# Rounding constant taken off by ScalarE in a copy, gated products moved from VectorE to GpSimd, and new orders for the four engines

## The chip, the cores and the metric

The kernel runs on one core of one Trainium2 chip. Its time is the device time of one execution in microseconds. The engines that compute are TensorE (PE in the profile, with its weight loads as PEld), VectorE (DVE), ScalarE (ACT) and GpSimd (POOL). SP issues most of the DMAs. Each engine works through its own queue in order; between engines there are only semaphores.

## The reference

The input x has the shape [4, 256, 128], the context [4, 64, 128]. Eight residual blocks follow each other, each on a layer norm of x. The two blocks which the change touches directly are the second and the last:

```python
x = x + xattn0(layernorm(x), ctx)      # 16 heads of 64, over 64 keys
x = x + bitlinear(gelu(bitlinear(layernorm(x), w1, b1)), w2, b2)
x = x + xattn1(layernorm(x), ctx)      # 16 heads of 8
x = x + ffn1(layernorm(x))             # int8 weights and low-rank parts, 128 -> 512 -> 128
x = x + xattn2(layernorm(x), ctx)      # one head
x = x + switch_attention(layernorm(x)) # 8 heads of 64 over 256 rows, 5 experts for values and outputs
x = x + xattn3(layernorm(x), ctx)      # 16 heads of 8, rotary
x = x + moe(layernorm(x))              # 8 experts, 128 -> 352 -> 128, the best 2 of each row count

# bitlinear(x, w, b)
xn = x * rsqrt(mean(x*x) + 1e-5)
scale = 127 / max(|xn|)                # of each row
xq = clip(round(xn * scale), -128, 127) / scale
wq = clip(round(w * s), -1, 1) / s     # s = 1 / mean|w|
return xq @ wq.T + b

# moe: every expert is computed for every row
h = silu(x @ gate_w[e].T) * (x @ up_w[e].T)
y = sum over e of w_te[:, e] * (h @ down_w[e].T)
```

## The kernel before, in words

**Batches.** The four batches of x (256 rows, two tiles of 128) run through all eight blocks independently. Each batch n has two of the eight PSUM banks (`ps`), which serve every product of that batch in turn. So inside a batch almost everything is a chain: TensorE fills the banks, ScalarE or VectorE reads them, TensorE may write again. Speed comes from having four chains under way. A preparation, P (weights folded for the first attention, ternary and int8 weights), runs as a fifth stream at the start.

**Stages.** The code of each engine has four stages for a batch: `s1` (attention 0 and the bitlinear block), `s2` (attention 1, ffn1, attention 2), `s3` (the switch attention), `s4` (attention 3, router, experts). They are generators, each `yield` ending a piece.

**Orders written out by hand.** The table `ORDER` has a string for each engine. `weave` takes one character after another and lets that stream (P, 0, 1, 2 or 3) issue its next piece. So the queue of each engine is fixed; an instruction whose semaphore is late holds up all that stands behind it, whichever batch it belongs to.

**The bitlinear block.** `rms_quant` (line 978) multiplies by the row's scale and adds ROUND = 12582912, which rounds to an integer in float32 (line 997, two tiles). One more VectorE instruction (line 999) takes ROUND off again and writes bf16. TensorE turns that (lines 1408 and 1418, bf16 transposes: two for the 128-wide operand, eight for the 512-wide one), ScalarE copies the turned values out of PSUM in bf16, and TensorE multiplies by ternary weights.

**The experts.** Each expert's 352 hidden columns are three units (128, 128, 96), so a batch has 24 units. A unit is one "up" piece of TensorE (line 1583): gate product and up product for 256 rows, side by side in one bank. ScalarE writes silu of the gate half to SBUF (line 706). VectorE multiplies that with the up half in PSUM and writes h to one of six buffers `HT` (line 1206); with this the bank is free. After three units a "down" piece (line 1596, twelve matmul instructions) multiplies h by the down weights. The down piece of expert e-1 stands one unit late, behind the first up piece of expert e. ScalarE weighs the result (`yw`, line 698), GpSimd adds it to x (line 514). An up piece may start when the piece two before it has left its bank (`slot_free`): before, that was when VectorE had done its h.

**GpSimd** also has the small steps of the norms (lines 417, 418), the value mixing of the switch attention (`vmix`, lines 484 to 494) and some more. It has no access to PSUM in this kernel's use: everything that it reads and writes is in SBUF.

Of the kernel before, what the change touches and what calls it, by code (L numbers as in the profile page):

```python
# [17 lines left out]
P = 128  # L18
# [5 lines left out]
FF = 512  # L24
# [33 lines left out]
    "pool": ("0032321P1P0P010001P111302303032210220110300000000102010011132211111120311122223122231203222223230303"  # L58
            "33123033333031001131200211123222122333233333"),
    "act": ("1P0PP2PPPPPPPPP0PPPP00PP0PPPPP0P1PPPP113PPP001101001031203030323022001213103000011121132001000233310"  # L60
            "1012110220020022130211102332131101231021223200101321233133220212102021212210230203230301130332321320"
            "3210030032013130010031003002102301030021111111003110121210100012121310023100231101021002212121303212"
            "311322113222212322223222122332233121232233223323333233333233323333333333333"),
    "dve": ("21P0PPPPPPPPP0P0P33P213P01PPP000PPPPPPPPPPP2P10P01P0100P1001PP10010P10P1P1PP101130233321221303030233"
            "1312232203330201213001002222001210230131112012211303231020120002212020301023202101231131330311201303"
            "2110321000032203020201003102212031002111121201130131013001311033320101202320110321231212122211232232"
            "3222232212332133223232333333233233333333333"),
    "pe": ("103PPPPPPPPPPPPP0PPPP0PPPP2P0PPPP00PPPP1PPPPPP1P00PP1PPPP000P1PP1P110000P1P1100330121102312030333200"
            "0102022313310010001122112333010131020322301100120212120021302031202121320232113131202103233122000001"
            "0313221312203023201210020121210112133202020033031103013321213102031000223220320130130001103120013012"  # L70
            "2001310110202012133131231130101101210010120312233012102031201300212223121130122311213213322322123232"
            "122322232323223122133223232323333233332333323333333333333"),
# [14 lines left out]
           ("xT6", 1), ("exp3", 2), ("probsT3", 2), ("valuesT3", 1), ("headsT3", 1), ("xT7", 1), ("r_exp", 2), ("silu", UNITS)]  # L87
ACT_SIDE = [("unitsT", 4), ("yw", 2 * E3)]
POOL_SIDE = [("sum", E3)]
DVE_OUT = [("var0", 2), ("xh0", 2), ("shift0", 2), ("norm0", 2), ("var1", 2), ("xh1", 2), ("quant1", 1), ("hid", 2),  # L90
           ("var_h", 2), ("quant2", 1), ("x1", 2),
# [3 lines left out]
           ("var6", 2), ("xh6", 2), ("q3", 1), ("shift3", 2), ("heads3", 2), ("x4", 1), ("var7", 2), ("xh7", 2), ("r_neg", 1),  # L95
           ("h", UNITS)]
DVE_SIDE = [("wte", 1)]
POOL_OUT = [("rs0", 2), ("xb0", 1), ("rs1", 2), ("rms1", 4), ("xb1", 1), ("rms2", 4), ("rs2", 2), ("xb2", 1), ("rs3", 2),
            ("xb3", 1), ("rs4", 2), ("rs5", 2), ("vmix", 16), ("rs6", 2), ("rs7", 2)]
# [21 lines left out]
def build(nc, x, wa, cols, rows, wb, wc, wd, lora, we, wo2, ctxn, gateup, down, const, mask0, mask1, mask2, out):  # L121
    ctx = ExitStack()
    with ctx:
# [25 lines left out]
        mhalf = sb("mhalf", [P, TILES])  # L149

# [12 lines left out]
        class Slot:  # L163


            def __init__(self, k):
# [7 lines left out]
                if k == 0:  # L174
                    self.E1 = sb("E1", [P, TILES, NC8 * P])
                    self.qbf, self.qTbf = (sb(name, [P, TILES, FF], BF16) for name in ("qbf", "qTbf"))
# [218 lines left out]
        def _(pool):  # L395
            pool.dma_start(m0w, mask0).then_inc(ld_m0, 16)
            pool.memset(KVbd[:, NC8 // 2:NC8, :, :], 0.0).then_inc(memsets, 1)
            pool.memset(mhalf[:, :], -0.5).then_inc(memsets, 1)
            pool.memset(ones_bf[:, :], 1.0).then_inc(memsets, 1)
# [5 lines left out]
            pool.wait_ge(memsets, 6)  # L405
# [91 lines left out]
            def s4(n):  # L497
# [8 lines left out]
                for kind, u in SLOTS:  # L506
                    if kind == "up":
                        continue
# [10 lines left out]
        def _(act):  # L519
# [67 lines left out]
            def s1(n):  # L587
# [13 lines left out]
                copy(qTbf[:, :, :], w.both.bitcast(BF16)[:, :, 0:FF]).then_inc(*act_out.mark(n, "quantT2"))  # L601

            def s2(n):
                w = batches[n]
# [1094 lines left out]
```

## Time and profile before

| | us |
|---|---|
| median of three runs (494.08, 494.16, 497.39) | 494.16 |
| the profiled execution | 497.42 |
| its span, first to last instruction | 495.4 |
| TensorE busy, of the span | 427.7 (86%) |
| VectorE busy | 353.1 (71%) |
| ScalarE busy | 259.0 (52%) |
| GpSimd busy | 173.0 (35%) |
| mean granted TensorE clock | 0.927 |

The profiled execution took 3.26 us more than the median. Its span leaves out 2.0 us around the first and the last instruction. The batches are staggered: batch 0 comes to its experts at about 314 us of the span, the last down piece of batch 3 ends at 491.7 us. The loads and the preparation fill the first 57 us and end at some 90 us.

### The profile page before, as it was taken

To read this page: it belongs to the slowest core of one execution; us is meant where nothing else is said; L and a number is where in the kernel's file an instruction comes from. 1 tells how busy PE (TensorE), PEld (TensorE's weight loads), DVE (VectorE), ACT (ScalarE), POOL (GpSimd) and SP (SyncE) were. 2 spreads that over 40 slices of the span, in tenths; PEclk is the share of its full clock that TensorE was granted. 3 is DMA by queue.
4 is the path that set the end of the run, shared out by engine and by line. 5 is a ranking of instruction groups with operands and counts; after the bars stand their busy time and mean duration, and the time that the engine had idled before them with its cause. 6 is when DMAs were issued, how large, how long until landed. Compare 5 with 4: busy or idle time off the path is not lost.

```text
span 495.4 us, 7581 instructions
## 1 busy us (share of the span) xinstructions
PE 427.7 (86%) x2708; PEld 321.8 (65%) x2708; DVE 353.1 (71%) x857; ACT 259.0 (52%) x554; POOL 173.0 (35%) x231
## 2 busy tenths in 40 slices
PE   5998885778765898997699778999899999999997
PEld 4586673226644665675475555677768888888885
DVE  4896888999898768847948876887778557344231
ACT  3226241145366358685645725788736448445443
POOL 5500214102433338879045505625710210121211
PEclk9979977689998599999769968999999999999999
DMA  8700000180000000000000000000000000000000
GB/s 301 262 1 1 0 2 1 59 292 0 1 1 1 0 1 0 2 1 2 0 0 1 1 1 1 2 1 1 1 0 1 2 1 11 1 2 11 1 11 12
DMA packets 7828, 12.29 MB, mean 25 GB/s; under 512 B 640, under 2 KB 6208, under 8 KB 7664
## 3 DMA queue, kind: packets, MB, share of 16 engines
q1 hardware_dynamic: 7696, 11.75, 7.1%
q8 instruction: 22, 0.36, 0.3%
q14 instruction: 14, 0.11, 0.1%
q0 software_dynamic: 96, 0.07, 0.1%
HBM read 11.29 MB, written 0.52 MB: 24 GB/s over the span
## 4 chain that ended last, share of the span: by engine, by line
PE 62%; DVE 24%; ACT 7%; issue 5%; DMA 1%; POOL 1%; POOLq 0%; DVEq 0%
PE ps L1583 16%; PE ps L1596 8%; DVE prod L1133 3%; PE ps L1509 3%; PE ps L1538 3%; PE ps L1522 2%; DVE mx L938 2%; PE ps L1339 2%; DVE prod L1138 2%; PE ps L1237 2%; PE ps L1258 2%; PE ps L1617 2%; PE ps L1503 2%; PE ps L1472 2%; PE ps L1400 1%
## 5 line engine op out<-in xcount | busy, mean ns | idle before, releaser
L1583 PE MATMUL ps<-XT,gu_sb 128*128 128x256 f32 (+1 forms) x384 | 93.9, 385 | 0.6 <-DVE MV L1206 0.5
L1206 DVE TENSOR_TENSOR MV<-MV,ps 128x256 f32<-128x256 f32 (+1 forms) x96 | 37.4, 415 | 55.8 <-ACT MV L706 55.7
L1583 PEld LDWEIGHTS ps<-XT,gu_sb 128*128 128x128 f32 (+1 forms) x384 | 65.0, 181 | 16.8 <-DVE MV L1206 3.6
L521 ACT ACTIVATE MV<-ps 128x1024 f32<-128x1024 f32 (+3 forms) x50 | 35.1, 714 | 39.2 <-PE ps L1553 8.2
L706 ACT ACTIVATE MV<-ps 128x256 f32<-128x256 f32 (+1 forms) x96 | 34.1, 382 | 39.0 <-PE ps L1583 37.0
L417 POOL TENSOR_SCALAR ve<-mv 128x2 f32<-128x2 f32 x32 | 7.1, 222 | 133.1 <-DVE mv L918 133.0
L1596 PE MATMUL ps<-dn_sb,MV 128*128 128x128 f32 (+1 forms) x384 | 49.0, 277 | 2.9 <-DVE MV L1206 2.9
L1596 PEld LDWEIGHTS ps<-dn_sb,MV 128*128 128x128 f32 (+1 forms) x384 | 46.6, 191 | 7.2 <-DVE MV L1206 5.0
L484 POOL TENSOR_TENSOR prod<-XG,wv 128x1280 f32<-128x1280 f32 x16 | 38.1, 2378 | 19.9 <-DVE wv L1106 18.7
L521 ACT ACTIVATE EF<-ps 128x1024 f32<-128x1024 f32 (+2 forms) x24 | 23.3, 970 | 27.7 <-PE ps L1408 8.9
L514 POOL TENSOR_TENSOR xall<-xall,XH 128x256 f32<-128x256 f32 x16 | 11.5, 725 | 68.1 <-ACT XH L698 68.0
L938 DVE TENSOR_REDUCE mx<-ps 128x16 f32<-128x1024 f32 x24 | 29.2, 1219 | 7.2 <-PE ps L1617 5.0
L661 ACT ACTIVATE EF<-ps,nmf 128x256 f32<-128x256 f32 x64 | 29.4, 474 | 9.3 <-DVE nmf L1115 9.1
L514 POOL TENSOR_TENSOR xall<-xall,XB 128x256 f32<-128x256 f32 x16 | 11.5, 725 | 57.2 <-ACT XB L698 57.0
L926 DVE TENSOR_SCALAR XH<-xall,mv,rs 128x128 f32<-128x128 f32 x64 | 24.9, 430 | 8.9 <-POOL rs L418 8.9
L521 ACT ACTIVATE XT<-ps 128x256 f32<-128x256 f32 x36 | 13.7, 381 | 33.0 <-PE ps L1326 24.4
L1133 DVE TENSOR_TENSOR prod<-ps,mo 128x1280 f32<-128x1280 f32 x16 | 23.8, 1485 | 3.8 <-PE ps L1547 3.4
L1115 DVE TENSOR_REDUCE nmf<-ps 128x4 f32<-128x1024 f32 x16 | 19.5, 1218 | 5.9 <-PE ps L1522 5.9
L418 POOL TENSOR_TENSOR rs<-ve,mhalf 128x2 f32<-128x2 f32 x32 | 22.7, 710 | 2.7
L1528 PE MATMUL ps<-const_sb,EF 128*128 128x128 f32 x128 | 17.7, 283 | 5.0 <-ACT EF L661 5.0
L1387 PE MATMUL ps<-MV,XT 128*128 128x512 f32 x32 | 18.8, 717 | 3.6 <-DVE E L946 2.1
L1522 PE MATMUL ps<-KF,MV 64*128 64x256 f32 x128 | 18.2, 402 | 4.2 <-ACT EF L521 2.8
(269 smaller groups left out, 960.4 us busy)
## 6 DMA issues: line engine op xcount, KB each, us to landing
gu_sb<-in_gateup SPq DMA_DIRECT2D x1, 2816.0 KB, 10.4
gu_sb<-in_wa SPq DMA_DIRECT2D x3, 512.0 KB, 8.2
dn_sb<-in_down SPq DMA_DIRECT2D x2, 512.0 KB, 12.4
we_sb<-in_we SPq DMA_DIRECT2D x1, 716.0 KB, 12.4
gu_sb<-in_wa SPq DMA_DIRECT2D x1, 640.0 KB, 4.5
wc_sb<-in_wc SPq DMA_DIRECT2D x1, 640.0 KB, 10.6
rows_sb<-in_rows SPq DMA_DIRECT2D x1, 576.0 KB, 7.5
xall<-in_x SPq DMA_DIRECT2D x1, 512.0 KB, 6.5
```

The costliest lines, as they stand in the source:

```text
L484: tiny(n, "vmix", lambda: pool.tensor_tensor(pr, t.XG[:, s, 0:XV].rearrange("p (e k) -> p e k", e=E2X).unsqueeze(2).to_broadcast([P, E2X, ...
L514: pool.tensor_tensor(w.X, w.X, w.Y[u % 2][:, :, :], ALU.add).then_inc(*pool_side.mark(n, "sum"))
L521: return act.activation(out_ap, in_ap, ACT.Copy)
L661: act.activation(t.EF[:, s, h, :], w.banks[r][:, j * S:(j + 1) * S], ACT.Exp, bias=t.nmf[:, s, h:h + 1], accum_out=t.smf[:, s, h:h + 1]).t ...
L706: act.activation(w.SG[u % 2][0:m, :], slot_bank(n, "up", u)[0:m, 0:256], ACT.Silu).then_inc(*act_out.mark(n, "silu"))
L926: dve.tensor_scalar(w.XH[:, s, :], w.X[:, s, :], w.mv[:, s, 0:1], w.rs[:, s:s + 1], ALU.subtract, ALU.mult).then_inc(*dve_out.mark(n, f"xh ...
L938: c.step(dve.tensor_reduce(w.mx[:, s, :], sc, X_AXIS, ALU.max))
L1133: c.step(dve.tensor_tensor(po, w.banks[s][:, 256 * half:256 * half + 256].rearrange("p (h k) -> p h k", k=DH2).unsqueeze(2).to_broadcast([ ...
L1206: dve.tensor_tensor(w.HT[u % 6][0:m, :], w.SG[u % 2][0:m, :], slot_bank(n, "up", u)[0:m, 256:512], ALU.mult).then_inc(*dve_out.mark(n, "h"))
L1522: pe.matmul(w.banks[r][:, j * S:(j + 1) * S], w.QF[rows_r, 2 * g + j, s * P:(s + 1) * P], t.KF[rows_r, 2 * g + j, :], start=True, stop=Tru ...
L1583: mm = pe.matmul(slot_bank(n, "up", u)[0:m, 256 * k:256 * k + 256], gu_sb[:, k, e * I3 + i0:e * I3 + i0 + m], batches[n].XT[:, :, :].rearr ...
L1596: mm = pe.matmul(slot_bank(n, "down", e)[:, s * D:(s + 1) * D], batches[n].HT[u % 6][0:m, s * P:(s + 1) * P], dn_sb[0:m, e, c, :], start=( ...
```

## The change

Three things are changed together.

1. Rounding. The VectorE instruction that took ROUND off is gone. The values with ROUND still in them stay in float32, TensorE turns them in float32, and ScalarE, in the copy out of PSUM that it had to do anyway, adds a bias of -ROUND (a new [128, 1] constant, set by one more memset on GpSimd) and writes bf16. The buffer `qbf` is gone; the mark `quant1` and `quant2` now comes twice, once from each tile.
2. Experts. ScalarE does two instructions for each unit, silu of the gate half and a copy of the up half into `HT`. GpSimd multiplies the two in place in SBUF. TensorE's `slot_free` now waits for ScalarE's copy, its down pieces for GpSimd. ScalarE gains the wait for an earlier down piece (`y`) which protects the six buffers.
3. `ORDER` has new strings for all four engines. Those of TensorE and ScalarE have as many pieces as before (457 and 375), that of GpSimd has 240 instead of 144, that of VectorE 247 instead of 343.

```diff
-           ... ("r_exp", 2), ("silu", UNITS)]
+           ... ("r_exp", 2), ("silu", 2 * UNITS)]
+            pool.memset(unround[:, :], -ROUND).then_inc(memsets, 1)
-            pool.wait_ge(memsets, 6)
+            pool.wait_ge(memsets, 7)
 # gpsimd, s4
                     if kind == "up":
-                        continue
+                        m = CHUNKS[u % 3][1]
+                        yield
+                        pool.wait_ge(*act_out.at(n, "silu", 2 * u + 2))
+                        pool.tensor_tensor(w.HT[u % 6][0:m, :], w.HT[u % 6][0:m, :], w.SG[u % 2][0:m, :],
+                                           ALU.mult).then_inc(*pool_out.mark(n, "h"))
 # scalar, s1 (and the same for quantT2)
-                copy(qTbf[:, :, 0:P], w.both.bitcast(BF16)[:, :, 0:P]).then_inc(*act_out.mark(n, "quantT1"))
+                act.activation(qTbf[:, :, 0:P], w.both[:, :, 0:P], ACT.Identity, bias=unround[:, 0:1]).then_inc(*act_out.mark(n, "quantT1"))
 # scalar, s4
                     if u >= 2:
-                        act.wait_ge(*dve_out.at(n, "h", u - 1))
+                        act.wait_ge(*pool_out.at(n, "h", u - 1))
                     act.activation(w.SG[u % 2][0:m, :], slot_bank(n, "up", u)[0:m, 0:256],
                                    ACT.Silu).then_inc(*act_out.mark(n, "silu"))
+                    if u >= 4 and u % 3 == 1:
+                        act.wait_ge(*pe_side.at(n, "y", u // 3))
+                    copy(w.HT[u % 6][0:m, :], slot_bank(n, "up", u)[0:m, 256:512]).then_inc(*act_out.mark(n, "silu"))
 # vector, rms_quant
                 for s in range(TILES):
-                    c.step(dve.tensor_scalar(E1[:, s, 0:width], src[:, s, :], s1[:, s:s + 1], ROUND, ALU.mult, ALU.add))
-                c.settle()
-                dve.tensor_scalar(w.slot.qbf[:, :, 0:width], E1[:, :, 0:width], ROUND, None,
-                                  ALU.subtract).then_inc(*dve_out.mark(n, mark))
+                    dve.tensor_scalar(E1[:, s, 0:width], src[:, s, :], s1[:, s:s + 1], ROUND, ALU.mult,
+                                      ALU.add).then_inc(*dve_out.mark(n, mark))
 # vector, s4
                     if kind == "up":
-                        m = CHUNKS[u % 3][1]
-                        yield
-                        dve.wait_ge(*act_out.at(n, "silu", u + 1))
-                        if u >= 4 and u % 3 == 1:
-                            dve.wait_ge(*pe_side.at(n, "y", u // 3))
-                        dve.tensor_tensor(w.HT[u % 6][0:m, :], w.SG[u % 2][0:m, :], slot_bank(n, "up", u)[0:m, 256:512],
-                                          ALU.mult).then_inc(*dve_out.mark(n, "h"))
 # tensor, s1 (and the same for quantT2)
-                    mm = pe.transpose(w.banks[s].bitcast(BF16)[:, 0:P], qbf[:, s, 0:P], ident_bf[:, :])
+                    mm = pe.transpose(w.banks[s][:, 0:P], E1[:, s, 0:P], ident)
 # tensor, slot_free and down_product
-                    pe.wait_ge(*dve_out.at(n, "h", k + 1))
+                    pe.wait_ge(*act_out.at(n, "silu", 2 * k + 2))
-                    pe.wait_ge(*dve_out.at(n, "h", u + 1))
+                    pe.wait_ge(*pool_out.at(n, "h", u + 1))
```

What the new strings do can be read by giving each character its piece. Of TensorE's pieces, 268 stood ahead of batch 0's first up piece; now 280 do. The twelve new ones are, of batch 3, two score pieces and three turning pieces of the switch attention (`units1`, `units2`, `unitsT0` to `unitsT2`), and of batch 1, all of attention 3 behind its scores (the two turning pieces of the probabilities, the two value pieces, `attn3`, `headsT3`, `proj3`). None has left. Of VectorE's pieces, 203 stood ahead of batch 0's router maximum (`r_neg`); now 209 do: three maxima of batch 3's switch attention, and of batch 1 the second softmax piece, the head norms and the sum with the next statistics. Batches 0 and 1 now do their experts interleaved, and batches 2 and 3 behind them likewise: the first up piece of batch 2 is number 385 in TensorE's string, it was 368, that of batch 3 is 409, it was 411.

ScalarE's functions need tables (the profile shows a table load where the function changes to another set). Going through ScalarE's strings with exp and tanh as one set, gelu as one and silu as one, the set changes 30 times before, which is the number of table loads in the trace, and 18 times in the new order.

## Rows read from the trace of the kernel before

**Rows 1.** The page: busy time by engine; then the chain that ended last, by engine.

```profile
PE 427.7 (86%) x2708; PEld 321.8 (65%) x2708; DVE 353.1 (71%) x857; ACT 259.0 (52%) x554; POOL 173.0 (35%) x231
PE 62%; DVE 24%; ACT 7%; issue 5%; DMA 1%; POOL 1%; POOLq 0%; DVEq 0%
```

**Rows 2.** Stretches, their length: PE, PEld, DVE, ACT, POOL busy us; PEclk, DMA.

```profile
57.00:150.00 93.00, 68.54 (x406) 45.62 (x405) 84.14 (x206) 35.89 (x46) 22.44 (x47) 0.87 0.15 47
150.00:313.00 163.00, 135.21 (x860) 96.54 (x860) 122.34 (x277) 95.31 (x214) 86.76 (x93) 0.87 0.00 1
235.00:247.00 12.00, 6.99 (x35) 4.81 (x36) 11.52 (x16) 7.65 (x19) 1.36 (x1) 0.79 0.00 1
313.00:376.00 63.00, 59.01 (x406) 44.43 (x403) 50.41 (x115) 45.07 (x100) 26.37 (x28) 1.00 0.01 1
376.00:489.00 113.00, 112.64 (x748) 96.19 (x747) 53.79 (x159) 60.76 (x156) 20.69 (x32) 1.00 0.02 4
```

**Rows 3.** Instructions in order: start us, us; around 61, 76 and 147 us.

```profile
61.49 0.29 DVE L999 TENSOR_SCALAR qbf<-E 128x256 bf16<-128x256 f32 x1
...
75.86 0.69 DVE L999 TENSOR_SCALAR qbf<-E 128x1024 bf16<-128x1024 f32 x1
76.61 0.62 PE L1418 MATMUL ps<-ident_bf,qbf 128*128 128x128 bf16 x8 [0.71 <-DVE qbf L999]
77.27 1.02 ACT L521 ACTIVATE qTbf<-ps 128x1024 bf16<-128x1024 bf16 x1 [5.32 <-PE ps L1418]
...
146.72 1.07 PE L1339 MATMUL ps<-const_sb,MV 128*128 128x128 f32 x8 [0.41 <-ACT MV L560]
147.82 1.02 ACT L521 ACTIVATE MV<-ps 128x1024 f32<-128x1024 f32 x1 [0.30 <-PE ps L1339]
```

**Rows 4.** Groups by line (forms together): busy, mean ns | idle before, releaser.

```profile
L1206 DVE TENSOR_TENSOR MV<-MV,ps 128x256 f32<-128x256 f32 (+1 forms) x96 | 37.4, 415 | 55.8 <-ACT MV L706 55.7
L706 ACT ACTIVATE MV<-ps 128x256 f32<-128x256 f32 (+1 forms) x96 | 34.1, 382 | 39.0 <-PE ps L1583 37.0
L514 POOL TENSOR_TENSOR xall<-xall,XB 128x256 f32<-128x256 f32 x16 | 11.5, 725 | 57.2 <-ACT XB L698 57.0
L706 ACT ACT_TABLE_LOAD x9 | 11.5, 1283 | 0.2
L1596 PE MATMUL ps<-dn_sb,MV 128*128 128x128 f32 (+1 forms) x384 | 49.0, 277 | 2.9 <-DVE MV L1206 2.9
L1115 DVE TENSOR_REDUCE nmf<-ps 128x4 f32<-128x1024 f32 x16 | 19.5, 1218 | 5.9 <-PE ps L1522 5.9
```

**Rows 5.** Line 1206 alone in a stretch: VectorE busy us; PEclk, DMA.

```profile
313.00:376.00 63.00, 8.76 (x22) 1.00 0.01 1
```

**Rows 6.** The chain, in order of time: start us, us, what.

```profile
314.14 1.92 PE ps L1583 x8
...
317.94 1.03 PE ps L1528 x8
...
321.88 1.11 PE ps L1522 x8
```

**Rows 7.** Instructions in order, 274 to 282 us: VectorE and GpSimd side by side.

```profile
275.46 0.73 POOL L492 TENSOR_TENSOR prod<-prod 128x256 f32<-128x256 f32 x1
275.58 1.29 DVE L1138 TENSOR_TENSOR prod<-prod 128x640 f32<-128x640 f32 x1
276.26 1.19 POOL L494 TENSOR_TENSOR MV<-prod 128x256 f32<-128x256 f32 x1
...
281.48 0.82 DVE L1138 TENSOR_TENSOR prod<-prod 128x640 f32<-128x640 f32 x1
```

**Rows 8.** The last unit and the last down piece.

```profile
490.02 1.66 PE L1596 MATMUL ps<-dn_sb,MV 128*128 128x128 f32 x12
490.08 0.38 ACT L706 ACTIVATE MV<-ps 96x256 f32<-96x256 f32 x1 [0.57 <-PE ps L1583]
490.50 0.42 DVE L1206 TENSOR_TENSOR MV<-MV,ps 96x256 f32<-96x256 f32 x1 [0.53 <-ACT MV L706]
```

More of the change, by code:

```diff
@@ L57 @@
 ORDER = {
[L58 to L72, printed above, removed]
+    "pool": ("0302P3P211P001000111130210303201132202001030000000110110111121132132310023112P1332323323230222231320"
+            "0202311201133001101112010010011000011010001210010030100311131100111001211122202222322222222223232333"
+            "2233322233333233233323323233223333333323"),
@@ new lines @@
+    "act": ("PPPPPPP2PPPP00PPP1P0P003PPP01PPPPPPPPP1P110P0P100110301021030130301223111212031001000230121111000302"
+            "2030010201211100233102201011031331231202310130222221313333120120222013333222221103300332321023213013"
+            "2013213121030030012001131101012031101101311010010000121210001000112001010113002220332110211012111332"
+            "312232322022322222222232233233223233233233223323333323322333233232333333323"),
+    "dve": ("PPPPPPPPP100P03PPP12P230PPP0003PP1PPPPPPPPPP21P0110010P0P0P01P1001P011P01P1PP01130131332122123030302"
+            "1322103201320320200103331222320010111210230311102103223103002102321020202320131133013032212113321131"
+            "20300213101123012232233323222223333322322233333"),
@@ new lines @@
+    "pe": ("1PPPPPPPPPPPPPP00PPPP0PPPP0PP0PP0P1PPPPPPPPPP1P001P1P00PP01PPPP1100PP0P30111003301111030222013001102"
+            "3133121201102233010011003220102111130032302020102210332011200211332010310131230122212332303100030120"
+            "2223213133302120212101012013303223220121103330321213120312030310021321113101023000310011100122221310"
+            "1021131301331103011000101020102200110100321020120101120300321323022311211212310123232223323222323222"
+            "222232233322323322323323332323323323332332332332333333323"),
@@ L86 @@
            ("xT5", 1), ("gate", 1), ("tanh", 1), ("qf", 1), ("kf", 1), ("unit_exp", 2 * H2), ("oT", 1), ("mixT", 1),
-           ("xT6", 1), ("exp3", 2), ("probsT3", 2), ("valuesT3", 1), ("headsT3", 1), ("xT7", 1), ("r_exp", 2), ("silu", UNITS)]
+           ("xT6", 1), ("exp3", 2), ("probsT3", 2), ("valuesT3", 1), ("headsT3", 1), ("xT7", 1), ("r_exp", 2), ("silu", 2 * UNITS)]
 ACT_SIDE = [("unitsT", 4), ("yw", 2 * E3)]
 POOL_SIDE = [("sum", E3)]
-DVE_OUT = [("var0", 2), ("xh0", 2), ("shift0", 2), ("norm0", 2), ("var1", 2), ("xh1", 2), ("quant1", 1), ("hid", 2),
-           ("var_h", 2), ("quant2", 1), ("x1", 2),
+DVE_OUT = [("var0", 2), ("xh0", 2), ("shift0", 2), ("norm0", 2), ("var1", 2), ("xh1", 2), ("quant1", 2), ("hid", 2),
+           ("var_h", 2), ("quant2", 2), ("x1", 2),
            ("var2", 2), ("xh2", 2), ("shift1", 2), ("heads1", 2), ("var3", 2), ("xh3", 2), ("var4", 2), ("xh4", 2),
@@ L149, in build @@
         mhalf = sb("mhalf", [P, TILES])
+        unround = sb("unround", [P, 1])
         MV = sb("MV", [P, 2, B, NC8 * P])
@@ L175, in __init__ @@
                     self.E1 = sb("E1", [P, TILES, NC8 * P])
-                    self.qbf, self.qTbf = (sb(name, [P, TILES, FF], BF16) for name in ("qbf", "qTbf"))
+                    self.qTbf = sb("qTbf", [P, TILES, FF], BF16)
                 else:
@@ L600, in s1 @@
                 act.wait_ge(*pe_out.at(n, "quantT2"))
-                copy(qTbf[:, :, :], w.both.bitcast(BF16)[:, :, 0:FF]).then_inc(*act_out.mark(n, "quantT2"))
+                act.activation(qTbf[:, :, :], w.both, ACT.Identity, bias=unround[:, 0:1]).then_inc(*act_out.mark(n, "quantT2"))
             def s2(n):
@@ L876, in prep @@
                         ternary_weights()
-                dve.wait_ge(memsets, 6)
+                dve.wait_ge(memsets, 7)
                 for v in Vbd[1:]:
```

16 lines of the change are left out of this document (7 added, 9 removed).

## The prediction

> **What bounds the kernel now.** I read the page's busy times first, then the chain, then a table of stretches. TensorE is busy 427.7 of 495.4 us and has 62% of the chain; VectorE has 24% of the chain, ScalarE 7% [rows 1]. The stretches say when [rows 2]. From 57 to 150 us VectorE is busy 84.1 of 93 us and TensorE 68.5: VectorE bounds. From 150 to 313 us neither is full (TensorE 135.2, VectorE 122.3 of 163 us): these are chains inside batches, now and then a VectorE knot such as 235 to 247 us, where VectorE has 11.5 of 12 us and TensorE idles for 5. From 313 to 376 us TensorE is busy 59.0 of 63, from 376 to 489 us 112.6 of 113: TensorE alone sets the end, at its full granted clock (1.00), where it was 0.87 from 57 to 313 us. So whatever the change does for VectorE after 376 us is worth nothing, and the room is before: TensorE idles (93 - 68.5) + (163 - 135.2) + (63 - 59.0) = 56 us between 57 and 376 us.
>
> The sum is made against the profiled execution (497.42 us, span 495.4) and the same difference is taken off the median of the runs, 494.16, which stands 3.26 lower.
>
> **1. The subtractions are gone.** Eight VectorE instructions, one of each size per batch; the sizes cost 0.29 and 0.69 us in batch 0 [rows 3]. Four of each make 3.9 us, with a settling wait each some 4.4. They lie in the stretch where VectorE bounds, or just behind it. On the path fully: -4.4; if only one of four pairs is: -1. I take -3, as 84 of 93 us there are VectorE's.
>
> **2. Turning in float32.** Eight bf16 transposes take 0.62 us, eight float32 ones 1.07 [rows 3]: +0.45 for the 512-wide operand of each batch, 1.8 in all, and little for the 128-wide one. They lie between VectorE and ScalarE inside one batch, where another batch can cover them: 0 to +2, I take +1. ScalarE's copy of 1024 elements costs 1.02 us in bf16 and 1.02 in float32 [rows 3], so reading float32 costs nothing. The added memset and the higher memset counts fall in the start, where the loads are still awaited: 0, and 0.2 if not.
>
> **3. VectorE's 96 products are gone.** 37.4 us [rows 4], of which 8.8 lie between 313 and 376 us [rows 5] and almost all the rest behind, where TensorE is full: worth 0. The 8.8 us lie where TensorE idles for 4.0 us in all [rows 2], so the gain is between 0 and 4; what is late next there is ScalarE and the attention chains of batches 2 and 3, so I take -1.5.
>
> **4. ScalarE's 96 copies.** Nearest row: silu of the same shape from PSUM, 382 ns [rows 4]; 36.7 us more. Against it stand twelve table loads fewer (30 to 18), at 1283 ns [rows 4] 15.4 us. ScalarE goes from 259 to some 280 us. After 313 us it was busy 105.8 of 176 us; with the copies and eight loads fewer there some 132, or 75%: loaded, not full. A bank was free 382 + 415 ns of work after the up piece, it is now after 2 x 382: nothing lost. The table loads were on the chain only here and there (ScalarE 7%): -1, between -3 and 0. The new wait for `y` on ScalarE costs nothing: the up piece that this copy reads stands behind that very down piece in TensorE's queue.
>
> **5. GpSimd's 96 products.** The nearest row is its sum of the same shape, both inputs in SBUF: 725 ns [rows 4]; 69.6 us more, 173 to 243 us, not full. But h comes later: after an up piece silu 0.38 and product 0.42 [rows 8] become 0.38, 0.38 and 0.725, 0.69 us more, some 1.9 us with the hops. Only the last third of a down piece needs the newest h; the two thirds before give about 0.9 us, and at least one up piece (four instructions of line 1583, half of 1.92 us, [rows 6]) stands between in nearly all cases. In the new TensorE string the last down piece of batch 3 has the one of batch 2 ahead of it, where before it followed directly upon its last unit [rows 8]; so the end itself gets no longer. Behind a late product on GpSimd's queue stand the value mixing of batches 2 and 3 and their norms' small steps, for which VectorE's normalisation waits. In all +1, between 0 and +6.
>
> **6. GpSimd and VectorE together.** What the rows show: VectorE's sum of two SBUF halves (line 1138) takes 0.82 us with GpSimd idle and 1.29 when it starts 0.12 us behind a GpSimd product, and the GpSimd product behind it 1.19 where an undisturbed one takes 0.73 [rows 7]. So they take turns. The change puts 70 us of such GpSimd work behind 313 us. There VectorE still has the mixing of batches 2 and 3, about 24 instructions with two SBUF inputs, each perhaps held for half a product: 24 x 0.36 = 8.7 us of VectorE, which no longer bounds. +1, between 0 and +8.7. (The Trainium skill, page "SBUF — State Buffer", section "Who interferes with whom", says that a VectorE instruction with two SBUF inputs and a GpSimd instruction that reads SBUF exclude each other. The rows agree. By that rule this term is above 0, and the sum -8; without it the term would be 0 and the sum -9.)
>
> **7. The orders.** They bring twelve TensorE pieces ahead of batch 0's first up piece and take none away. Two score pieces at 1.11 and three turning pieces at 1.03 [rows 6], two probability turnings at 1.07 [rows 3] make 7.5; the two value pieces, `attn3`, `headsT3`, `proj3` are some 2.3 by their sizes (an estimate): 9.8 us of work that TensorE no longer has to do in its full stretch. To VectorE's side six pieces come ahead: three maxima (1.2 us each [rows 4]), a softmax piece of two such parts, head norms, a sum with statistics: about 8.4 us, an estimate from their sizes. If VectorE's extra falls wholly on the time to that point, the gain is 9.8 - 8.4 = 1.4; if it goes into VectorE's idle time (41 of 163 us from 150 to 313), it is 9.8. I take the middle, -5.5. A fuller TensorE there might also keep its clock at 1.00 instead of 0.87; that I leave to the upper case.
>
> **Sum:** -3 + 1 - 1.5 - 1 + 1 + 1 - 5.5 = -8.0: 489.4 for the profiled execution, **486.2** against the median. Its own range, by the ends of the terms taken half together, 479 to 491.
>
> **Rivals.**
> - **A: little comes of it (22%).** The new order only exchanges which batch waits, the extra VectorE work comes on the path (term 7 at -1.4), collisions (term 6) and late h take the rest: -3 + 1 - 1.5 + 0 + 2 + 2 - 1.4 = -0.9: 493. For it: VectorE is at 90% from 57 to 150 us and the change takes only 4 of 84 us there. Against it: 41 idle us of VectorE behind.
> - **B: TensorE fills up early (12%).** All of terms 1, 3 and 7 count (-4.4 - 4 - 9.8), ScalarE's loads -2, and the clock stays up: the 135.2 busy us from 150 to 313 at 0.87 would shrink; 2 us of that make it about -20 with nothing against: 474 to 478. Against it: nothing shortens the chain inside a batch.
> - **C: the down pieces wait for GpSimd (21%).** Place: line 1596, 32 pieces after 313 us. Every one not covered costs the added 0.69 us; all of them 22 us, so -8 + 22 = +14: 508. The gain is eaten when 12 of the 32 wait fully, and it is slower by 1% when 19 do. ScalarE at 75% with exp work of other batches between silu and copy, and GpSimd with the long value products of batches 2 and 3 ahead of an h in its queue, speak for it; the interleaving of batches 0 with 1 and 2 with 3, mostly two or more pieces between a unit and its down piece, against.
> - **The change may not do what it says:** if the ScalarE copy with a bias needed a table of its own, eight or more loads of 1.28 us would come back. The fused bias copies that ScalarE makes in the kernel now (the query in attention 1, line 609) come with no load at their line, so I give it no chance of its own.
>
> **Numbers.** Forecast case 45%, A 22%, B 12%, C 21%. About 1% (489.2 and 499.1) is what can be told from no change. Forecast and B are faster, less 3% of the forecast's upper edge; A is the middle, with that 3%; C is slower. Faster 0.54, same 0.25, slower 0.21. The range leaves out the lower half of B and most of C, about 20%: 476 to 501.
>
> **What would show it.** Term 1: no line 999, VectorE's busy share still near 90% from 57 to 150 us, and the start of batch 1's `s2` earlier by 2 to 3 us. Term 3: VectorE busy about 312 us in all, hardly idle where it was before 376. Term 4: ScalarE near 280 us busy, 18 table loads. Term 5: products of some 725 ns on GpSimd; TensorE's idle time ahead of line 1596 released by GpSimd near 3 us in sum (it was 2.9 for VectorE [rows 4]). If it is above 12 us, C holds. Term 7: batch 0's first up piece between 311 and 318 us of the span, and TensorE full from there on. If it starts behind 320 us, or if TensorE idles more than 15 us after it, the forecast is wrong; if it starts ahead of 308 us, B.

## The result and the profile after

The changed kernel takes 476.38 us (median of four, 474.82 to 483.02) against 494.12 for the kernel before; the ratio is 0.963, with an interval of 0.957 to 0.970. That is 17.7 us less, where 8.0 were forecast. The direction held, the time lies at the very edge of the range, and the gain is more than double of what was forecast. The ratios in this document leave out executions more than 1.5% above the fastest of the same kernel, as the first profiled one, which took 483.02 us with a span of 480.8. A second profile (e5), taken later beside other runs, has a span of 474.0. Both are used below.

The page after, busy times and chain, then two groups by line (columns as in [rows 1] and [rows 4]):

```profile
PE 421.1 (88%) x2704; PEld 318.2 (66%) x2708; DVE 323.6 (67%) x753; ACT 269.3 (56%) x638; POOL 242.4 (50%) x328
PE 56%; DVE 22%; POOL 9%; ACT 8%; issue 3%; DMA 1%; POOLq 0%; DVEq 0%; ACTq 0%
...
L512 POOL TENSOR_TENSOR MV<-MV 128x256 f32<-128x256 f32 (+1 forms) x96 | 71.6, 760 | 36.0 <-ACT MV L526 35.4
...
L1594 PE MATMUL ps<-dn_sb,MV 128*128 128x128 f32 (+1 forms) x384 | 47.7, 276 | 0.4 <-POOL MV L512 0.4
```

GpSimd's load came as forecast: 242 us, its product 760 ns where 725 were taken. ScalarE is busy 269 us, not 280, and VectorE 324, not 312. Line 1594 (line 1596 before) is the row to look at: TensorE idled 2.9 us ahead of its down products before [rows 4], released by VectorE, and idles 0.4 us now, released by GpSimd, though the way to h is some 0.7 us longer (the estimate of term 5).

The rest is best seen by cutting the span in two at the start of batch 0's first up piece, at 314.1 us before and 312.5 after. From here on, "ahead of the cut" and "behind the cut" mean the parts on its two sides. The kernel before:

```profile
0.00:314.10 314.10, 254.50 (x1549) 179.56 (x1549) 249.11 (x584) 152.92 (x299) 125.60 (x172) 0.89 0.11 37
314.10:495.40 181.30, 173.22 (x1162) 142.25 (x1160) 103.97 (x274) 106.12 (x257) 47.45 (x60) 1.00 0.01 4
```

The changed kernel, first profile:

```profile
0.00:312.50 312.50, 258.37 (x1642) 182.58 (x1647) 252.71 (x588) 158.09 (x323) 130.37 (x178) 0.91 0.11 37
312.50:480.80 168.30, 162.72 (x1064) 135.59 (x1062) 70.86 (x166) 111.22 (x315) 112.02 (x151) 1.00 0.02 4
```

The changed kernel, second profile:

```profile
0.00:305.70 305.70, 249.00 (x1643) 176.89 (x1648) 254.06 (x588) 158.05 (x323) 130.09 (x178) 0.95 0.11 38
305.70:474.00 168.30, 162.67 (x1064) 135.62 (x1062) 70.80 (x166) 111.22 (x315) 111.97 (x151) 1.00 0.02 4
```

(Length, then busy us and instructions of PE, PEld, DVE, ACT, POOL, the clock, the DMAs.) The part behind the cut is 168.3 us in both profiles, 13.0 less than before: TensorE's work there fell from 173.2 to 162.7 us (98 matmul instructions fewer, now ahead of the cut), its idle time from 8.1 to 5.6. The part ahead of the cut holds that work more, and 3.6 us more of VectorE, and still is 1.6 us shorter in one profile and 8.4 in the other. Between those two the code and the part behind the cut are the same; the granted clock ahead of it differs, 0.91 and 0.95, and with it the 6.8 us.

### The profile page after: what moved, and what is told of

The parts are those of the page before. It is cut to its first block, busy times and chain, and to the rows that moved or that the text cites. A ratio compares the mean times of both kernels' runs of the same rounds, so it can differ in the third digit from the quotient of the medians.

```text
span 480.8 us, 7625 instructions
## 1 busy us (share of the span) xinstructions
PE 421.1 (88%) x2704; PEld 318.2 (66%) x2708; DVE 323.6 (67%) x753; ACT 269.3 (56%) x638; POOL 242.4 (50%) x328
## 4 chain that ended last, share of the span: by engine, by line
PE 56%; DVE 22%; POOL 9%; ACT 8%; issue 3%; DMA 1%; POOLq 0%; DVEq 0%; ACTq 0%
PE ps L1581 16%; PE ps L1594 8%; POOL prod L485 3%; PE ps L1536 3%; PE ps L1399 3%; PE ps L1338 3%; DVE mx L946 3%; ACT MV L526 2%; PE ps L1386 2%; POOL prod L490 2%; PE ps L1236 2%; DVE prod L1139 2%; PE ps L1526 1%; DVE XH L934 1%; PE ps L1446 1%
## 5 line engine op out<-in xcount | busy, mean ns | idle before, releaser
L1581 PE MATMUL ps<-XT,gu_sb 128*128 128x256 f32 (+1 forms) x384 | 92.1, 383 | 0.8 <-ACT MV L526 0.7
L512 POOL TENSOR_TENSOR MV<-MV 128x256 f32<-128x256 f32 (+1 forms) x96 | 71.6, 760 | 36.0 <-ACT MV L526 35.4
L526 ACT ACTIVATE MV<-ps 128x256 f32<-128x256 f32 (+5 forms) x146 | 71.7, 500 | 28.4 <-PE ps L1243 6.7
L711 ACT ACTIVATE MV<-ps 128x256 f32<-128x256 f32 (+1 forms) x96 | 37.1, 386 | 30.5 <-PE ps L1581 28.6
L1594 PE MATMUL ps<-dn_sb,MV 128*128 128x128 f32 (+1 forms) x384 | 47.7, 276 | 0.4 <-POOL MV L512 0.4
L485 POOL TENSOR_TENSOR prod<-XG,wv 128x1280 f32<-128x1280 f32 x16 | 37.9, 2371 | 17.3 <-DVE wv L1112 16.6
L526 ACT ACTIVATE XT<-ps 128x256 f32<-128x256 f32 x36 | 13.7, 383 | 25.6 <-PE ps L1325 22.5
L526 ACT ACTIVATE EF<-ps 128x1024 f32<-128x1024 f32 x20 | 20.6, 1032 | 7.7 <-PE ps L1526 3.8
L490 POOL TENSOR_TENSOR prod<-prod 128x512 f32<-128x512 f32 x16 | 20.6, 1287 | 0.6
L565 ACT ACTIVATE MV<-MV 128x1024 f32<-128x1024 f32 x16 | 16.7, 1052 | 5.6 <-DVE MV L954 5.1
L1338 PE MATMUL ps<-const_sb,MV 128*128 128x128 f32 x128 | 17.7, 285 | 1.8 <-ACT MV L526 1.2
```

Of the source, the lines that this page charges most:

```text
L485: tiny(n, "vmix", lambda: pool.tensor_tensor(pr, t.XG[:, s, 0:XV].rearrange("p (e k) -> p e k", e=E2X).unsqueeze(2).to_broadcast([P, E2X, ...
L490: tiny(n, "vmix", lambda: pool.tensor_tensor(t.prod[:, 0:512], t.prod[:, 0:512], t.prod[:, 512:1024], ALU.add))
L512: pool.tensor_tensor(w.HT[u % 6][0:m, :], w.HT[u % 6][0:m, :], w.SG[u % 2][0:m, :], ALU.mult).then_inc(*pool_out.mark(n, "h"))
L526: return act.activation(out_ap, in_ap, ACT.Copy)
L711: act.activation(w.SG[u % 2][0:m, :], slot_bank(n, "up", u)[0:m, 0:256], ACT.Silu).then_inc(*act_out.mark(n, "silu"))
L1338: mm = pe.transpose(w.flat[:, c * P:(c + 1) * P], E[:, s, c * P:(c + 1) * P], ident)
```

## The experiments

All were timed beside runs of the kernel before on the same chip; the ratio is to those. "Behind the cut" is the span from batch 0's first up piece to the end, in the run's own profile, with TensorE's idle time in it. Of each edit only the telling lines are shown, without the semaphore marks (`then_inc`) at their ends and without the strings of `ORDER`.

| run | ratio (95%) | behind the cut, TensorE idle, us |
|---|---|---|
| kernel before | 1 | 181.3, 8.1 |
| changed kernel (e5) | 0.963 (0.956 to 0.969) | 168.3, 5.6 |
| e1 rounding alone | 0.999 (0.995 to 1.003) | 182.9, 8.0 |
| e2 experts' part alone | 1.030 (1.022 to 1.039) | 197.3, 16.6 |
| e12 the same, products earlier | 1.017 (1.009 to 1.026) | 190.5, 15.3 |
| e4 both moves, old orders | 1.027 (1.018 to 1.037) | 194.3, 16.5 |
| e3 new orders alone | 1.011 (1.001 to 1.022) | 186.3, 19.0 |
| e11 the same, other placing | 1.010 (1.001 to 1.019) | 182.1, 15.4 |
| e6 changed, rounding undone | 0.976 (0.967 to 0.984) | 168.3, 5.7 |
| e7 changed, VectorE +40 us | 0.985 (0.974 to 0.997) | 177.6, 12.6 |
| e8 changed, GpSimd +70 us | 1.044 (1.038 to 1.051) | 207.8, 31.7 |
| e10 changed, ScalarE's loads back | 0.985 (0.979 to 0.992) | 177.3, 12.8 |

Idle time is not the whole of a loss in the last column. In several runs (not in e10 and e12) the mean clock behind the cut is lower too, and TensorE's own work takes longer: 167.4 us at 0.97 in e3, 165.0 at 0.98 in e7, 176.1 at 0.96 in e8, against 162.7 at 1.00 in the changed kernel.

**The theories.** Theory 1: the gain comes from the new orders, and they need the room that the moves make; neither pays alone. Theory 2: the moves pay by themselves. Theory 3: the orders alone are all of it.

**e1, the rounding alone.** The kernel before with this part of the change only:

```diff
-                dve.tensor_scalar(w.slot.qbf[:, :, 0:width], E1[:, :, 0:width], ROUND, None, ALU.subtract)
-                copy(qTbf[:, :, :], w.both.bitcast(BF16)[:, :, 0:FF])
+                act.activation(qTbf[:, :, :], w.both, ACT.Identity, bias=unround[:, 0:1])
```

> The kernel before with only the rounding part: no subtraction on VectorE, float32 turning on TensorE, ScalarE's copy with the bias; old orders. My term 1 and 2 (-3 and +1) say 492.1, ratio 0.996. If VectorE's 4.4 us lie wholly on the path from 57 to 150 us: 489.7, ratio 0.991. If the fixed orders leave the freed time unused: 494, ratio 1.000.

Measured: 0.999 (0.995 to 1.003); my price of -3 + 1 was too high for the part by itself. In its profile the first up piece starts at 310.9 us, against 314.1 and 312.8 (e9) in the kernel before, and the part behind the cut is 1.6 us longer, at a clock of 0.99. So something is gained ahead of the cut in this one profile, but the ratio shows nothing of it.

**e2 and e12, the experts' part alone.** GpSimd's 96 products are put into its old string, in e2 where the trace had VectorE's, 0.4 us later, and in e12 1 us earlier than in e2; only VectorE's products leave VectorE's string.

```diff
-                        dve.tensor_tensor(w.HT[u % 6][0:m, :], w.SG[u % 2][0:m, :], slot_bank(n, "up", u)[0:m, 256:512], ALU.mult)
+                    copy(w.HT[u % 6][0:m, :], slot_bank(n, "up", u)[0:m, 256:512])
+                        pool.tensor_tensor(w.HT[u % 6][0:m, :], w.HT[u % 6][0:m, :], w.SG[u % 2][0:m, :], ALU.mult)
```

> The kernel before with only the experts' part: ScalarE copies the up half, GpSimd multiplies. TensorE's and ScalarE's orders are the old ones; VectorE's is the old one without its 96 products; in GpSimd's old order the 96 products stand where the trace of before had VectorE's, 0.4 us later. Theory 1 (the gain is in the orders; the move makes the room): no gain or a loss, 494 to 499, ratio 1.00 to 1.01, as nothing comes earlier in TensorE's queue and h comes 0.7 us later. Theory 2 (the move itself brings the gain, by VectorE's 8.8 us between 313 and 376 us): 488 to 490, ratio 0.99.

> The experts' part alone in the old orders once more, with GpSimd's products standing 1 us earlier in its string than in the first such run (ratio 1.030). If my placing in GpSimd's string made the loss, this ratio differs by more than 0.01; if it is TensorE's old order, whose down pieces come too soon for a later h, it stays at 1.02 to 1.04, and TensorE idles some 9 us ahead of the down pieces again.

Measured: 1.030 (1.022 to 1.039) and 1.017 (1.009 to 1.026). The down products' group, first of e2:

```profile
L1595 PE MATMUL ps<-dn_sb,MV 128*128 128x128 f32 (+1 forms) x384 | 52.6, 283 | 9.0 <-POOL MV L510 8.8
```

and of e12:

```profile
L1595 PE MATMUL ps<-dn_sb,MV 128*128 128x128 f32 (+1 forms) x384 | 50.8, 279 | 7.5 <-POOL MV L510 7.5
```

Here the late h stands on the path, as rival C had it: 9.0 and 7.5 us ahead of line 1595, against 2.9 before. The placing matters, by 1.3 of the 3.0%, but a loss stays with both. Theory 2 falls: the move alone is slower.

**e4, both moves in the old orders.** The changed kernel with the old strings, treated as in e2.

> Both moves (rounding and experts) and the orders of before, with VectorE's products taken out of its string and put into GpSimd's as in the run with the experts' part alone. Theory 1: the sum of the two parts without orders, 490 to 497, ratio 0.99 to 1.005; the missing 14 to 20 us are the new orders'. Theory 2: 484 or less, ratio 0.98.

Measured: 1.027 (1.018 to 1.037), slower than expected. The new strings are thus worth 5 to 6% to the new operations, 505.0 against 474.0 us of span; GpSimd's products stood as in e2, so up to 1.3% of it may be their placing.

**e3 and e11, the new orders alone.** Old operations in the new strings; VectorE's products stand in its new string where silu was ready. In e3 the router's weights of a batch stand ahead of its first product, in e11 behind its second.

```diff
+                yield from router_weights()
                 for kind, u in SLOTS:
                     if kind == "up":
                         ...
-                        if u == 1:
-                            yield from router_weights()
```

> The operations of the kernel before, all of them, in the new orders: TensorE's and ScalarE's strings are the new ones, GpSimd's is the new one without products, in VectorE's new string the 96 products stand where the trace of after had silu ready, and the router's weights stand ahead of the first product. Theory 1 (orders and moves need each other): VectorE is again too full where the new order crowds it, 486 to 492, ratio 0.985 to 0.995. Theory 3 (the orders are all of it, and could have been had without the moves): 476 to 480, ratio 0.965 to 0.972.

> The orders alone once more, with the old operations, but VectorE's string made otherwise: the router's weights of each batch stand behind its second product, as in the kernel before, and the products 0.2 us earlier. In the first such run (ratio 1.011) the weights stood ahead of the first product and took VectorE 9 us instead of 3, as their small instructions waited for GpSimd. If that placing was the whole loss: 476 to 482, ratio 0.965 to 0.975, and the moves would not be needed. If VectorE's queue is the reason whatever the placing: 488 to 500, ratio 0.985 to 1.01.

Measured: 1.011 (1.001 to 1.022) and 1.010 (1.001 to 1.019), e3 more than I had for theory 1, e11 at the end of what I had. TensorE's up and down products in e3:

```profile
L1582 PE MATMUL ps<-XT,gu_sb 128*128 128x256 f32 (+1 forms) x384 | 95.0, 391 | 12.5 <-DVE MV L1207 12.3
L1595 PE MATMUL ps<-dn_sb,MV 128*128 128x128 f32 (+1 forms) x384 | 47.7, 276 | 0.9 <-DVE MV L1207 0.8
```

and in e11:

```profile
L1583 PE MATMUL ps<-XT,gu_sb 128*128 128x256 f32 (+1 forms) x384 | 93.9, 386 | 4.6 <-DVE MV L1206 4.4
L1596 PE MATMUL ps<-dn_sb,MV 128*128 128x128 f32 (+1 forms) x384 | 49.3, 281 | 6.5 <-DVE MV L1206 6.4
```

The placing changes where TensorE waits for VectorE's product (ahead of the next up piece in e3, ahead of the down piece in e11): 13.4 and 11.1 us in all, against 3.5 before and 1.2 in the changed kernel. Most of it in e3, and nearly half in e11, is one wait in the first 20 us behind the cut. In e3:

```profile
325.17 3.73 PE L1582 MATMUL ps<-XT,gu_sb 128*96 128x256 f32 x8 [8.71 <-DVE MV L1207]
```

and in e11:

```profile
333.17 2.93 PE L1596 MATMUL ps<-dn_sb,MV 128*128 128x128 f32 x12 [4.94 <-DVE MV L1206]
```

In both the product in question stands on VectorE's queue behind batch 0's router weights, a chain of small instructions that took from 315.7 to 324.7 us in e3 and from 325.1 to 332.7 in e11 (its first three steps are lines 1186, 1188 and 972). The changed kernel has these weights three places later, behind batch 1's router maximum and one piece each of batches 2 and 3, and there no product of VectorE is left for TensorE to wait for. Behind the first 20 us TensorE idles 10.2 us in e3 and 9.9 in e11, against 5.0 in the changed kernel.

All runs with TensorE's new string have 1064 matmul instructions behind the cut, those with the old one 1162, whatever the operations. So the pulling ahead is the orders' doing. The start of the cut is less clear: 313.0 us in e3, at a mean clock of 0.92, but 321.0 in e11 at 0.89. What the move of the products buys, in these runs, is that TensorE does not wait behind the cut. Theory 3 fails for these two placings only. An order searched anew for the old operations, above all one with batch 0's router weights behind its third product, was not tried and stays an open rival.

**e5, the changed kernel again.**

> The changed kernel itself once more, on the same chip and beside the same runs of the kernel before as the next three: ratio 0.963 again, and a second profile, in which I expect the first up piece of batch 0 near 312 us, as in the first one, less what a higher granted clock ahead of it saves.

Measured: 0.963 (0.956 to 0.969); its profile is the second one above. A third one (e13) is cut at 306.3 us and again 168.3 us long behind it.

**e7, more work for VectorE.**

```diff
+                        dve.tensor_reduce(junk[:, 24 * n + u:24 * n + u + 1], const_sb[:, 128:384], X_AXIS, ALU.add)
```

> The changed kernel with 96 reductions of 128x256 on VectorE (some 0.4 us each, 40 us in all, no wait, result unused) at the places in its queue where the run of the orders alone had the 96 products. If VectorE's time was the reason why the new orders don't work with the old products: 488 to 500, as there. If it was the waiting (a product waits for silu, and all that stands behind it in VectorE's queue waits too): 476 to 482, within 1% of the changed kernel.

Measured: 0.985 (0.974 to 0.997), some 2.3% above the changed kernel and at the near end of what stood for VectorE's time; the part behind the cut is 9.3 us longer. Up products:

```profile
L1584 PE MATMUL ps<-XT,gu_sb 128*128 128x256 f32 (+1 forms) x384 | 93.3, 387 | 5.4 <-ACT pr L695 4.6 <-ACT MV L528 0.7
```

The releaser is the router's exp (`pr`, line 695), which waits for VectorE's router maximum. It is a single wait, and VectorE's queue says what held it:

```profile
308.88 2.17 DVE L1196 TENSOR_TENSOR pr<-pr,rmx 128x16 f32<-128x16 f32 x1
...
318.83 0.74 DVE L1211 TENSOR_REDUCE junk<-const_sb 128x1 f32<-128x256 f32 x2
319.49 0.17 DVE L1186 TENSOR_REDUCE rmx<-ps 128x2 f32<-128x16 f32 x1
...
320.55 2.08 PE L1584 MATMUL ps<-XT,gu_sb 128*128 128x256 f32 x4 [4.60 <-ACT pr L695]
```

Batch 1's router maximum (line 1186) came at 319.5 us; in the changed kernel's second profile, cut at nearly the same time, it came at 311.8. Ahead of it stood batch 0's router weights, from 308.7 to 318.8 us, and only 0.74 us of added reductions. The reason is that e7 took its places in VectorE's string from e3: it has these weights three places earlier than the changed kernel, ahead of batch 1's maximum instead of behind it. So this run changes two things. 4.6 of its 9.3 us are the wait that the changed place made; TensorE's work behind the cut is 2.4 us longer, with a clock of 0.66 in the ten microseconds with that wait; and the remaining 2.3 us of idle time, of which 2.0 are one wait for a norm of VectorE (line 936), are what is left for the 33 us of reductions. So it is not shown that VectorE's time is the larger part of what the products cost.

**e8, more work for GpSimd.**

```diff
+                        pool.tensor_tensor(junk[:, :], const_sb[:, 128:384], const_sb[:, 384:640], ALU.mult)
```

> The changed kernel with one more product of 128x256 on GpSimd behind each of the 96 (725 ns, two inputs in SBUF, result unused), 70 us more. Rival C was that GpSimd's late products hold the down pieces. If GpSimd has that much room (it is busy 60.3 of 98 us from 376 to 474 us), 476 to 482; if its queue is near the edge, each unit of the last stretch then costs 1.45 us of GpSimd against 1.3 us of TensorE, and the time is 495 to 520.

Measured: 1.044 (1.038 to 1.051), 8.5% above the changed kernel. Down products and the added instruction:

```profile
L1600 PE MATMUL ps<-dn_sb,MV 128*128 128x128 f32 (+1 forms) x384 | 54.8, 285 | 18.6 <-POOL MV L515 17.1 <-ACT MV L532 1.4
L519 POOL TENSOR_TENSOR junk<-const_sb 128x256 f32<-128x256 f32 x96 | 71.8, 748 | 0.0
```

Of 71.8 us added 39.5 show behind the cut (207.8 against 168.3): 26.1 of idle time, most of it ahead of the down pieces, and 13.4 of TensorE's work at a lower clock. VectorE, which got nothing to do, is busy 94.8 us there instead of 70.9, so part of the idle time can have come through it. Rival C is real, and its edge lies between one product for each unit (0.76 us, 0.4 us of waiting in all) and two.

**e10, table loads put back.** Six exps of one column, their results unused, were added for batch 0.

```diff
+                    if n == 0 and u in (3, 6, 9, 12, 15, 18):
+                        act.activation(junk[:, u // 3:u // 3 + 1], const_sb[:, 128:129], ACT.Exp)
```

> The changed kernel with six exps of one column on ScalarE, each ahead of a silu of batch 0 (units 3, 6, 9, 12, 15, 18, result unused): up to twelve table loads of 1.28 us come back, 15.4 us of ScalarE, between 315 and 385 us. Term 4 priced the loads saved at -1. If ScalarE's slack covers them: under 2 us slower, ratio to before near 0.966. If ScalarE with two instructions for each unit has no room for them, 6 to 12 us slower, ratio 0.975 to 0.987.

Measured: 0.985 (0.979 to 0.992), 2.3% above the changed kernel. Three of its groups:

```profile
L714 ACT ACT_TABLE_LOAD x11 | 14.1, 1283 | 0.1
L713 ACT ACT_TABLE_LOAD x6 | 7.7, 1283 | 1.5 <-POOL MV L513 1.4
...
L1584 PE MATMUL ps<-XT,gu_sb 128*128 128x256 f32 (+1 forms) x384 | 93.0, 385 | 6.9 <-ACT MV L527 6.0 <-ACT pr L694 0.8
```

Twelve loads came back (six at line 713, and eleven instead of five at line 714) with 16.1 us of ScalarE, and the part behind the cut is 9.0 us longer. TensorE waits for ScalarE's copy (line 527), which now frees the bank: 6.0 us ahead of the up products, against 0.7 without the loads. So ScalarE's time in this stretch is not slack: here twelve loads are worth 9.0 us, where term 4 had priced copies and loads together at -1.

**e6, e13 and e14, the rounding undone.** The changed kernel with the subtraction back on VectorE and bf16 turning.

```diff
+                dve.tensor_scalar(w.slot.qbf[:, :, 0:width], E1[:, :, 0:width], ROUND, None, ALU.subtract)
-                act.activation(qTbf[:, :, :], w.both, ACT.Identity, bias=unround[:, 0:1])
+                copy(qTbf[:, :, :], w.both.bitcast(BF16)[:, :, 0:FF])
```

> The changed kernel with the old rounding (subtraction on VectorE, bf16 turning); the new orders and the experts' part stay. VectorE gets 4.4 us back where it is busiest. If that is on the path in the new orders, as my term 1 said (-3), it takes 2 to 4 us longer than the changed kernel, ratio to before near 0.970; if it is hidden as in the run of the rounding alone (0.999), under 1 us, ratio 0.963 to 0.965.

> The changed kernel again, for spans and clocks side by side with the next run. Behind batch 0's first up piece 168.3 us, as in both profiles so far; the part ahead of it 305 to 313 us, shorter the higher the granted clock. Ratio 0.960 to 0.966.

> The changed kernel with the old rounding again. Behind the first up piece 168.3 us too. If the rounding part's worth is VectorE's 4.4 us on the path ahead of it, the spans at equal mean clock are 3 to 4 us longer than the changed kernel's, and the ratio is near 0.970; if it is worth only what it does to the granted clock, the spans at equal clock agree within 1 us, and its clocks are lower on average.

Measured: e6 0.976 (0.967 to 0.984), e14 0.973 (0.964 to 0.981), the changed kernel beside them 0.963 twice (e13: 0.957 to 0.968). So in the new orders the rounding part is worth some 1%, where alone it is worth nothing. The executions with their mean clocks tell more: with it undone the clock was 0.923 to 0.950 in ten executions, with it 0.943 to 0.971 in sixteen. At like clocks, 0.943 to 0.954, the spans are 479.0, 483.2, 483.5, 483.2, 480.9 undone (mean 482.0) and 480.8, 480.6, 478.4, 478.3 with it (mean 479.5). Some 2.5 us are left at equal clock, a small difference beside a spread of 4.5 us in the first group, and between the two cases that I had set up for e14; the rest goes with the lower clock. Behind the cut all five profiles, of the changed kernel and of this one, are 168.3 us long. The stretch that tells, e14 first:

```profile
150.00:225.00 75.00, 63.60 (x432) 43.63 (x433) 59.73 (x137) 46.70 (x106) 50.69 (x56) 0.93 0.00 1
```

and e13:

```profile
150.00:225.00 75.00, 61.99 (x444) 43.36 (x444) 60.15 (x136) 50.94 (x116) 50.73 (x53) 0.99 0.00 1
```

In the same 75 us TensorE is busy 1.6 us longer and gets twelve matmuls fewer done at 0.93. Why the clock is granted less often without the rounding part is not shown.

**e9, the kernel before again.**

> The kernel before itself, profiled once more: ratio 1.00. The changed kernel's two profiles differ by 6.8 us, all of it between 200 and 300 us, where the granted clock was 0.92 in the one (from 150 to 313 us) and 0.99 in the other. If the kernel before has the same two ways, its second profile may show 491 us of span at a clock of 0.937, with the 4 us missing in the same stretch; otherwise 495 again.

Measured: 1.000 (0.995 to 1.005), span 494.1 at 0.923, the cut at 312.8 us and again 181.3 us behind it:

```profile
312.80:494.10 181.30, 173.26 (x1162) 142.27 (x1160) 104.08 (x274) 106.30 (x257) 47.59 (x60) 1.00 0.01 4
```

Its executions had spans from 491.1 us at a clock of 0.937 to 497.5 at 0.920, so the kernel before has a spread too; as both its profiles are 181.3 us long behind the cut, it seems to lie ahead of it. None of them reached the 0.96 to 0.97 that most executions of the changed kernel had.

## Why the prediction was wrong in size

The forecast was right that TensorE's full stretch sets the end, that the bulk of the gain is in what the orders pull ahead of it, and where rival C would stand. It missed the size by its prices. The 17.7 us are 10.5 of work moved ahead of the cut (forecast 5.5), 2.5 less idle time behind it (forecast 2 more), 1.6 ahead of the cut and 3.1 between the profiled pair and the medians (forecast 4.5 for terms 1 to 4). The time lies in the interval of rival B, 474 to 478, to which I gave 12%. B's main place was right, the full value of term 7 and a clock that stays higher ahead of the cut, but its terms 1 and 3 at full value are not shown, and as written its terms add up to 22.2, not 20. The time still touches my range because that took in the upper half of B, not by anything in the sum.

- **Term 7, the orders: the step that failed most.** 9.8 us of TensorE's work ahead of the cut, measured 10.5. I took -5.5, halfway to the case where VectorE's 8.4 us more would lie on the path. They did not: VectorE had 3.6 us more ahead of the cut (8.4 less 3.9 for the subtractions is 4.5), and the first up piece still came 1.6 us earlier. The full 9.8 was the right end; from 150 to 313 us VectorE's idle time took its additions.
- **Terms 5 and 6, late h and collisions: +2 in all, measured -2.5.** TensorE's idle time behind the cut fell from 8.1 to 5.6 us, the same 2.5 us as ahead of the down pieces (2.9 to 0.4). The new order puts more between a unit and its down piece, so that GpSimd's later product costs less waiting (0.4 us) than VectorE's earlier one did (2.9). I had read the spacing from the strings for this, but priced it as if it could only limit the loss. Without that spacing the loss is there: e2, e4, e12. No run prices the collisions by themselves.
- **Term 4, ScalarE: -1.** The load was too high and the room wrong. The 96 copies took 387 ns each but overlap with the silu ahead of them and added only 25.6 us (284.6 in e2 against 259.0, with 30 loads in both), not 36.7. ScalarE is busy 111.2 us of 168.3 behind the cut (132 of 176 forecast), and yet twelve loads put back cost 9.0 us there (e10). A mean of 66% said nothing on the moments when a bank waits. What copies and saved loads are worth together was not measured.
- **Term 3, VectorE's products: -1.5.** I had priced VectorE's time by TensorE's 4.0 idle us. With the products back on VectorE in the new orders, the part behind the cut is 14 to 18 us longer (e11, e3). Much of that is a product caught behind batch 0's router weights, a wait in the queue that the term did not name. What VectorE's bare time is worth stays open: e7 leaves some 2.3 us of idle time for 33 us of it. The -1.5 is neither confirmed nor refuted.
- **Terms 1 and 2, the rounding: -3 and +1.** Alone 0.1% (e1); in the new orders some 2.5 us at equal clock and about 1% as measured (e6, e14).
- **The clock** was left to the upper case. The executions of the changed kernel nearest its median ran at 0.968 to 0.971; those of the kernel before, in the runs that list them, at 0.917 to 0.940. The profiled pair differs by 14.6 us of span, the medians by 17.7: the 3.1 us between are not in any of my terms. Why the clock is higher with the new orders is not shown.

Put together for the profiled pair: 10.5 of work and 2.5 of idle time behind the cut, 1.6 ahead of it, 14.6 us. The terms are not independent, which my sum took them to be: each part alone is between 0.1% faster and 3% slower, all three together are 3.7% faster.

Term 6's mechanism was right; its size is not settled. VectorE was to be busy 312 us; it is 323.6 and 324.9 busy. In the second profile, VectorE's small router instructions beside GpSimd's products:

```profile
315.37 2.37 POOL L485 TENSOR_TENSOR prod<-XG,wv 128x1280 f32<-128x1280 f32 x1
...
315.95 1.82 DVE L1194 TENSOR_TENSOR pr<-pr,rmx 128x16 f32<-128x16 f32 x1
...
319.85 2.81 POOL L512 TENSOR_TENSOR MV<-MV 128x256 f32<-128x256 f32 x4 [2.12 <-ACT MV L526]
319.92 0.67 DVE L980 TENSOR_TENSOR QT<-pr 128x2 f32<-128x2 f32 x1
320.52 0.17 DVE L983 TENSOR_TENSOR QT<-pr 128x14 f32<-128x14 f32 x1
320.60 0.69 DVE L980 TENSOR_TENSOR QT<-pr 128x4 f32<-128x4 f32 x1
```

An instruction on two or four elements takes 0.67 to 0.69 us when it meets a GpSimd product, as long as that product, and 0.17 when it doesn't. VectorE has some 12 us more than counted, against the 8.7 that I had as the upper end. Not all of it can be the moved products: with both moves in the old orders (e4) it is 321.3 against the same 312, and with the orders alone (e3), without a single such product, VectorE is busy 358.5 us where the kernel before has 353.1. The 1.82 us above stand beside a value mixing (line 485) that the kernel before has too. I had counted the mixing with two SBUF inputs and left out the router's small pieces. What these microseconds cost no run shows. (The Trainium skill, page "SBUF — State Buffer", section "Who interferes with whom", says that the port pair which the two share is an exclusive lock, and that the order of issue decides who blocks. The trace agrees: 0.67 to 0.69 us beside products of 0.70 us each.)

## What to carry to other kernels

Where in-order queues are written out by hand, price a move of work and the order that goes with it together: count what the new order puts ahead of the bounding engine's full stretch, and take the full value of that work unless the other engine was already without idle time up to that point. Before believing that an engine has room because it is busy two thirds of a stretch, look at what it releases: ScalarE and GpSimd here free banks and feed products, and in this kernel 16 and 72 us more on them cost 9 and 40. An operation moved to a slower engine can lower the waiting, if the order puts enough other batches' work between it and its reader. And when a run is to price one thing, here an engine's time, compare its queues with the original's piece by piece: three places in e7's string made half of what the run seemed to measure.

## What the runs showed of the hardware that I had not expected

TensorE's granted clock differs between executions of the same kernel, and the time with it: spans of 472.7 us at 0.971 to 480.8 at 0.943 for the changed kernel. In the profiles all of it lies ahead of the cut, where TensorE has idle time between its work; behind it, where TensorE is nearly always busy, the clock is 1.00 and the length is the same to 0.1 us in five profiles of two kernels (168.3). Where an order made TensorE wait there, the clock fell: in e7 the ten microseconds with the 4.6 us of waiting have a mean of 0.66, between the two levels of 1.2 and 2.4 GHz, and in e3 the ten from 323 us on, in which the wait of 8.7 us ends, have the same.

A VectorE instruction with two SBUF inputs can lose the length of a whole GpSimd instruction, however small it is itself: 0.17 us became 0.69 beside a 0.7 us product, and one on 16 elements took 1.82 beside one of 2.37.
